# Second spiking layer with 384-column matmuls, its bias added on GpSimd, and another order of first loads

**Profiler page.** How to read it: one execution, slowest core, us unless ns; L and a number is a source line. 1 busy time by engine, 2 the same in 40 slices (tenths; PEclk the granted TensorE clock), 3 DMA queues, 4 the chain that set the end, 5 groups by cost and what they waited for, 6 DMA issues and landing times.

```text
span 577.4 us, 12304 instructions; the slowest of 8 cores (571.1 to 577.4 us)
## 1 busy us (share of the span) xinstructions
PE 558.7 (97%) x3838; PEld 546.5 (95%) x3838; DVE 521.2 (90%) x1703; ACT 367.8 (64%) x927; POOL 313.6 (54%) x492
## 2 busy tenths in 40 slices
PE   6889999999999999999999999999999999999995
PEld 6779999999999999999999999999999999999895
DVE  5648899999999999999999999999999999979776
ACT  2456775777767576776757667775757777675641
POOL 1327746675555567655556766555566655555620
PEclk8779999999999999999999999999999999999998
DMA  8933334423234343313434331333434132121000
GB/s 219 211 86 111 110 110 111 124 64 83 90 110 124 111 124 87 98 51 111 124 110 124 108 105 36 103 118 109 124 110 125 58 80 98 55 69 62 9 8 20
DMA packets 15740, 56.18 MB, mean 97 GB/s; under 512 B 2743, under 2 KB 8252, under 8 KB 12604
## 3 DMA queue, kind: packets, MB, share of 16 engines
q1 hardware_dynamic: 15676, 55.40, 33.9%
HBM read 52.25 MB, written 3.15 MB: 96 GB/s over the span
## 4 chain that ended last, share of the span: by engine, by line
PE 86%; DVE 4%; SPq 3%; DMA 2%; issue 2%; POOL 1%; ACT 1%; POOLq 0%; DVEq 0%
PE f_ps L374 15%; PE f_ps L375 14%; PE f_ps L334 13%; PE f_ps L336 13%; PE lif_ps L420 9%; PE lif_ps L436 7%; PE t_ps L360 4%; PE t_ps L361 4%; SPq L305 2%; DMA xT<-x_cols 2%; PE misc_ps L385 2%; PE f_ps L420 2%; POOL mixed L954 1%; DVE bn L631 1%; PE misc_ps L394 1%
## 5 line engine op out<-in xcount | busy, mean ns | idle before, releaser
L954 POOL TENSOR_TENSOR mixed<-gelu,mixed 128x192 f32<-128x192 f32 x256 | 138.2, 572 | 27.1 <-DVE mixed L774 27.0
L334 PE MATMUL f_ps<-fc_w,xT 96*128 96x196 f32 x512 | 130.5, 336 | 3.9 <-ACT xT L511 2.2
L374 PE MATMUL f_ps<-fc_main,hT_main 128*128 128x192 f32 x512 | 130.0, 335 | 0.6 <-ACT hT_tail L522 0.3
L336 PE MATMUL f_ps<-fc_w,xT 97*128 97x196 f32 x512 | 129.2, 333 | 0.0
L375 PE MATMUL f_ps<-fc_tail,hT_tail 68*128 68x192 f32 x512 | 125.9, 327 | 0.0
L938 POOL TENSOR_TENSOR rstd<-var,minus_half 128x2 f32<-128x2 f32 x32 | 22.4, 701 | 187.4 <-DVE var L705 187.4
L334 PEld LDWEIGHTS f_ps<-fc_w,xT 96*128 96x128 f32 x512 | 90.9, 193 | 5.5 <-ACT gelu L506 2.8
L336 PEld LDWEIGHTS f_ps<-fc_w,xT 97*128 97x128 f32 x512 | 93.1, 193 | 0.0
L375 PEld LDWEIGHTS f_ps<-fc_tail,hT_tail 68*128 68x128 f32 x512 | 91.0, 191 | 0.0
L631 DVE BATCH_NORM_STATS2 bn<-xT 96x6 f32<-96x512 f32 x128 | 79.9, 676 | 11.0 <-DMA xT<-x_cols 11.0
L374 PEld LDWEIGHTS f_ps<-fc_main,hT_main 128*128 128x128 f32 x512 | 84.3, 191 | 4.1 <-issue 3.3
(11 more groups left out here) (103 smaller groups left out, 1131.6 us busy)
## 6 DMA issues: line engine op xcount, KB each, us to landing
xT<-x_cols SPq DMA_DIRECT2D x32, 768.0 KB, 7.4
xs<-x_rows SPq DMA_DIRECT2D x32, 768.0 KB, 4.8
out<-result SPq DMA_DIRECT2D x32, 96.0 KB, 4.3
w_raw<-w_t SPq DMA_DIRECT2D x1, 576.0 KB
u<-w_t SPq DMA_DIRECT2D x1, 384.0 KB
u<-w_t SPq DMA_DIRECT2D x2, 192.0 KB
fc_w<-fc_cat SPq DMA_DIRECT2D x2, 73.5 KB
fc_main<-fc_rows SPq DMA_DIRECT2D x1, 96.0 KB
```

The source lines that it names most:

```text
L334: nc.tensor.matmul(f1_out[p % 2][:, a, :], cols[0:CUT, 0, tile], fc1_w[0:CUT, 0, :], start=True, stop=False)
L336: last = nc.tensor.matmul(f1_out[p % 2][:, a, :], cols[:, 1, tile], fc1_w[:, 1, :], start=False, stop=True)
L374: nc.tensor.matmul(f2_out[p % 2][:, a, :], hT_main[:, tile], fc2_main[:], start=True, stop=False)
L954: last = nc.gpsimd.tensor_tensor(mixed[i % 2][:, j, 0:C].rearrange("p (e u) -> p e u", e=E), gelu[i % 2][:, j, :].rearrange("p (e u) -> p ...
```

**Old kernel.**

- median of 3 runs: 578.65 us (577.47 to 579.06)
- the profiled execution: own time, span of its slowest core: 579.19 us, 577.4 us
- spans of the 8 cores: 571.1 to 577.4 us
- TensorE busy: 558.7 us (97%)
- VectorE busy: 521.2 us (90%)
- ScalarE busy: 367.8 us (64%)
- GpSimd busy: 313.6 us (54%)
- chain that ended last: PE 86%, DVE 4%, SPq 3%, DMA 2%, issue 2%
- second spiking layer's matmuls (L436): 384 with 192 columns
- idle of VectorE ahead of the channel statistics (L631), on DMA: 11.0 us

**Reference program.**

```python
x = x + moe(group_norm(x))        # x: (32, 32, 32, 192); top 2 of 4 experts, 48 hidden each, exact GELU
x = x + spiking(group_norm(x))

def lif_multistep(x):             # over the leading axis, 32 steps
    def step(v, xt):
        v = v + (xt - v) / 2.0
        s = (v - 1.0 >= 0).astype(x.dtype)
        v = v * (1.0 - s)
        return (v, s)
    _, spikes = lax.scan(step, jnp.zeros_like(x[0]), x)
    return spikes

def spiking(x):
    h = jnp.einsum('tbnd,hd->tbnh', x, W1) + b1      # 192 -> 768
    s1 = lif_multistep(h)
    y = jnp.einsum('tbnh,dh->tbnd', s1, W2) + b2     # 768 -> 192
    return lif_multistep(y)
```

**Modification.** In the second spiking layer the high and the low part of w2 move past each spikes block in one matmul of 384 columns, so that an image takes 6 matmuls; their products land in two halves of the accumulator bank. VectorE adds the low half to half of the carry and then the high half to that. The carry (old potential plus whole bias) is computed by GpSimd, which waits for the new potential and signals the carry. At the start, image 0's columns come in two loads, its normalisation is done in four pieces so that fc1 can begin on the first half of the positions, and the constants of fc2 have a semaphore of their own. Image 3's columns and image 1's rows are issued ahead of the spiking weights, whose preparation moves one iteration later. The rows of ones are set by GpSimd. ScalarE's normalisation of image 1 is one slot earlier, and TensorE gets six more dummy matmuls after slot 3 of iteration 0.

```diff
--- before.py
+++ after.py
@@ -139,7 +139,7 @@
         half_b1 = sb("half_b1", [P, M])
         w2_raw = sb("w2_raw", [P, M, C])
         w2_parts = sb("w2_parts", [P, M, 2, C], F32R)
-        half_b2 = sb("half_b2", [P, C])
+        b2_rows = sb("b2_rows", [P, C])
 
 
         xT = [sb(f"xT{r}", [CUT + 1, 2, S]) for r in range(COL_RING)]
@@ -216,10 +216,14 @@
         gn1_out = f2_ps[1][0:CUT, 2 * C:2 * C + 4]
 
         first_in = sem("first_in")
+        fc2_in = sem("fc2_in")
+        first_cols = sem("first_cols")
+        first_xhat = sem("first_xhat")
         second_in = sem("second_in")
         cols_loaded = [sem(f"cols_loaded{r}") for r in range(COL_RING)]
         rows_loaded = [sem(f"rows_loaded{r}") for r in range(ROW_RING)]
         ones_set = sem("ones_set")
+        rows_set = sem("rows_set")
         constants_set = sem("constants_set")
         halved = sem("halved")
         weights_hi = sem("weights_hi")
@@ -258,12 +262,14 @@
         chain_done = sem("chain_done")
         lif2_done = sem("lif2_done")
         y_read = sem("y_read")
+        v2_ready = sem("v2_ready")
+        carry2_ready = sem("carry2_ready")
         result_ready = sem("result_ready")
         stored = [sem(f"stored{r}") for r in range(RES_RING)]
 
         dve_landed = sem("dve_landed")
 
-        FIRST_LOADS, SECOND_LOADS, WARM_UP = 7, 9, 12
+        FIRST_LOADS, FC2_LOADS, SECOND_LOADS, WARM_UP = 5, 5, 6, 12
 
         block = ctx.enter_context(nc.Block())
 
@@ -283,30 +289,35 @@
                     sp.wait_ge(x1_ready, PAIRS * (i - ROW_RING) + PAIRS)
                 sp.dma_start(xs[r][:], x_rows[i]).then_inc(rows_loaded[r], 16)
 
-            load_cols(0)
+            sp.dma_start(xT[0][0:CUT, 0, :], x_cols[0][:, 0, :]).then_inc(first_cols, 16)
+            sp.dma_start(xT[0][0:CUT, 1, :], x_cols[0][:, 1, :]).then_inc(cols_loaded[0], 16)
             for dst, src in (
                 (gmean[:], group_mean),
                 (fc1_w[0:CUT, 0, :], fc1_cat[0:CUT]), (fc1_w[0:CUT, 1, :], fc1_cat[CUT:C]),
                 (fc1_w[CUT:CUT + 1, 1, 0:C], fc1_b),
                 (fc1_w[CUT:CUT + 1, 1, C:CE], router_b.rearrange("(a e) -> a e", a=1)),
-                (ident[:], identity), (gmask[:], group_mask),
             ):
                 sp.dma_start(dst, src).then_inc(first_in, 16)
             load_cols(1)
             load_cols(2)
+            for dst, src in (
+                (ident[:], identity), (gmask[:], group_mask),
+                (fc2_main[:], fc2_rows[0:P]), (fc2_tail[0:TAIL], fc2_rows[P:C]), (fc2_tail[TAIL:TAIL + E], fc2_b),
+            ):
+                sp.dma_start(dst, src).then_inc(fc2_in, 16)
             load_rows(0)
+            load_cols(3)
+            load_rows(1)
             for dst, src in (
-                (fc2_main[:], fc2_rows[0:P]), (fc2_tail[0:TAIL], fc2_rows[P:C]), (fc2_tail[TAIL:TAIL + E], fc2_b),
                 (w1_raw, w1_t[0:P]), (w1_tail_raw[0:TAIL], w1_t[P:C]), (w1_tail_raw[TAIL:P], w1_t[P:C]),
                 (w2_raw, w2_t.rearrange("(m p) c -> p m c", p=P)),
                 (half_b1[:], b1.rearrange("(m p) -> p m", p=P)),
-                (half_b2[:], b2.rearrange("(a c) -> a c", a=1).to_broadcast([P, C])),
+                (b2_rows[:], b2.rearrange("(a c) -> a c", a=1).to_broadcast([P, C])),
             ):
                 sp.dma_start(dst, src, allow_slow_non_contiguous=True).then_inc(second_in, 16)
-            load_rows(1)
 
             for i in range(ITERATIONS):
-                if i + 3 < T:
+                if 4 <= i + 3 < T:
                     load_cols(i + 3)
                 if 2 <= i + 1 < T:
                     load_rows(i + 1)
@@ -323,7 +334,9 @@
         @block.tensor
         def _(pe):
             def fc1(i, p):
-                if p == 0:
+                if i == 0 and p == 0:
+                    pe.wait_ge(first_xhat, 1)
+                elif p == 0 or (i, p) == (0, 2):
                     pe.wait_ge(xhat_ready, i + 1)
 
                 if PAIRS * i + p >= 2:
@@ -432,15 +445,15 @@
                     if m % HALF_M == 0:
 
                         pe.wait_ge(chain_done, chains_before[q] + 2 * n + m // HALF_M + 1)
-                    for part in range(2):
-                        last = nc.tensor.matmul(lif_ps[:, 0:C], spikes[:, m, n, :], w2_parts[:, m, part, :],
-                                                start=m == 0 and part == 0, stop=m == M - 1 and part == 1)
+                    last = nc.tensor.matmul(lif_ps[:, 0:2 * C], spikes[:, m, n, :],
+                                            w2_parts[:, m, :, :].rearrange("p a c -> p (a c)"), start=m == 0,
+                                            stop=m == M - 1)
                 last.then_inc(lif2_done, 1)
 
 
-            def warm_up(count):
+            def warm_up(count, bank=t_ps[1]):
                 for _ in range(count):
-                    nc.tensor.matmul(t_ps[1][:, 0:P], ones[:], ones[:], start=True, stop=True)
+                    nc.tensor.matmul(bank[:, 0:P], ones[:], ones[:], start=True, stop=True)
 
             pe.wait_ge(ones_set, 1)
             warm_up(WARM_UP)
@@ -456,7 +469,7 @@
                     if 0 <= t < T:
                         if slot == 4:
                             if t == 0:
-                                pe.wait_ge(second_in, 16 * SECOND_LOADS)
+                                pe.wait_ge(fc2_in, 16 * FC2_LOADS)
                             transposes(t, 0)
                             transposes(t, 1)
                         elif slot in (5, 6):
@@ -471,11 +484,13 @@
                     if (i, slot) == (-2, 6):
                         warm_up(WARM_UP)
 
-                        pe.wait_ge(ones_set, 2)
+                        pe.wait_ge(rows_set, 1)
                     for q, n in plan["lif2"].get((i, slot), []):
                         lif2(q, n)
                     for q, unit in plan["lif1"].get((i, slot), []):
                         lif1(q, unit)
+                    if (i, slot) == (0, 3):
+                        warm_up(WARM_UP // 2, lif_ps)
                     if (i, slot) in ((T, 8), (T + 1, 2)):
                         warm_up(WARM_UP)
 
@@ -486,7 +501,6 @@
                 if part == 0:
                     act.wait_ge(second_in, 16 * SECOND_LOADS)
                     nc.scalar.activation(half_b1[:], half_b1[:], ACT.Identity, scale=0.5)
-                    nc.scalar.activation(half_b2[:], half_b2[:], ACT.Identity, scale=0.5)
                     nc.scalar.activation(w2_raw, w2_raw, ACT.Identity, scale=0.5).then_inc(halved, 1)
                 elif part == 1:
                     nc.scalar.activation(w1_hi[:], w1_raw, ACT.Identity)
@@ -512,6 +526,15 @@
                                             scale=rstd1[:, g:g + 1])
                 if g == 1:
                     last.then_inc(xhat_ready, 1)
+
+            def normalize_first():
+                act.wait_ge(rstd1_ready, 1)
+                for h in range(2):
+                    for g in range(2):
+                        place = xT[0][0:CUT, g, S // 2 * h:S // 2 * h + S // 2]
+                        last = nc.scalar.activation(place, place, ACT.Identity, bias=shift1[:, g:g + 1],
+                                                    scale=rstd1[:, g:g + 1])
+                    last.then_inc(first_xhat if h == 0 else xhat_ready, 1)
 
             def out_of_psum(t, p):
                 act.wait_ge(hT_written, PAIRS * t + p + 1)
@@ -590,8 +613,10 @@
                     if 4 <= slot <= 6 and 0 <= t < T:
                         out_of_psum(t, slot - 3)
 
-                    earlier = 2 if i == 0 else 0
-                    if slot in (4 - earlier, 5 - earlier) and 0 <= i + 1 < T:
+                    earlier = 3 if i == 0 else 0
+                    if (i, slot) == (-1, 4):
+                        normalize_first()
+                    if slot in (4 - earlier, 5 - earlier) and 1 <= i + 1 < T:
                         normalize(i + 1, slot + earlier - 4)
                     if 0 <= t < T:
                         if slot == 7:
@@ -603,8 +628,8 @@
                         normalize_own(i - 2)
                     for q in plan["high"].get((i, slot), []):
                         high(q)
-                    if slot == 8 and 0 <= i < 3:
-                        weights_high(i)
+                    if slot == 8 and 1 <= i < 4:
+                        weights_high(i - 1)
                     for q, unit in plan["lif1"].get((i, slot), []):
                         potential_inputs(q, unit)
 
@@ -624,7 +649,10 @@
                     dve.wait_ge(dve_landed, landed[name])
 
             def channel_stats(i, g):
-                dve.wait_ge(cols_loaded[i % COL_RING], 16 * (i // COL_RING + 1))
+                if (i, g) == (0, 0):
+                    dve.wait_ge(first_cols, 16)
+                else:
+                    dve.wait_ge(cols_loaded[i % COL_RING], 16 * (i // COL_RING + 1))
                 cols = xT[i % COL_RING]
                 for h in range(2):
```

(52 more changed lines are left out.)

**Predicted.** The prediction took TensorE to bound the body, with VectorE close behind. It counted 8 us from the second layer's matmuls and 6 us from the start, together 14 us: 564.5 us, range 557 to 572.

**After the run.** Slower: a run takes 1.3% more time than it did.

The changed kernel takes 585.56 us (585.14 to 585.93, 4 runs) against 578.06 us: the ratio is 1.0134, with a 95% interval of 1.0108 to 1.016. It is slower by 7.5 us where 14 us less were forecast, and lies outside the range.

A forecast was written before the change was run, and what follows sets the result against it.

The forecast's parts named there:

- TensorE is the bound: Body of the run: TensorE sets the pace, busy 142.99 of 143 us at full clock, VectorE close behind at 138.07.
- VectorE's 3% of idle time: Body: VectorE's 4.93 us idle in 143 would not let all 12.5 us of TensorE's saving through; 8 counted.
- The size of the saving: Second spiking layer: six 384-column matmuls take about 1.0 us instead of 1.40, at most 12.5 us over 32 images.
- VectorE's exchange of the carry for a second sum: Second spiking layer: VectorE loses a carry of 0.355 us and gains a sum of about that size.
- The 16.3 us per image behind its idle time of 0.56 us: Body: VectorE's idle time, 4.93 us in 143, is about 0.56 us per image of 16.3 us.
- The price of GpSimd's add: Second layer's carry: GpSimd's added instruction may slow VectorE a little; an add estimated at 0.57 us from neighbours.
- its way to a slower kernel: Body: VectorE held through each GpSimd add needs 0.77 us more per image, about 585 us without start gain; slower 0.04.
- The start: Start: earlier image 0, image 3's columns no longer late, dummy matmuls perhaps keeping the clock; 6 of about 11 us counted.

**Why the prediction was wrong.**

**The main cause.** The prediction expected a faster kernel and got a slower one, 585.6 us against 578.1. GpSimd's new add for the carry was put between the expert mixing and the "halves", its partial sums for the second group norm, which VectorE needs next; GpSimd took them up in the order of its program. In every second image the last halves came 0.47 us later, VectorE waited 1.16 us for them instead of 0.20, and a pair of images took 33.50 us instead of 33.23. In the tail (from the last image's expert weights to the end) the same place lengthened an idle time of TensorE from 1.35 to 1.82 us, and on six of the eight cores, the slowest among them, the clock then fell to half. Moving this one call behind the halves brought the changed kernel from 585.6 to 578.15 us, level with the kernel before (ratio 1.0001). The second layer put alone into the kernel before cost 1.3%, all of the loss; the new start put in alone cost 0.1%, hardly clear of noise (ratio 1.0014, 1.0 to 1.0028).

**"TensorE is the bound": the step that failed first.** It rested on TensorE busy for 142.99 of 143 us. With half of the second layer's matmuls left out of the kernel before, 0.7 us per image and more than the change takes, a pair stayed at 33.22 us. With 0.34 us per image, 0.68 per pair, taken from VectorE instead, a pair fell by 0.23 us to 32.99 us. So VectorE, busy for 138.07 of 143 us, set the pace, with something close behind it (likely TensorE; not isolated). That GpSimd is in the loop is seen from the late halves; the rest of the loop (weights, mix, halves, sums, statistics, next image's weights) is read from the programs and the timeline. VectorE's 3% of idle time were no room to spare: from 107 to 536 us it waited 8.0 us in all for results of fc2, a little each time, and still 7.3 us when TensorE's work was cut. The Trainium skill ("Perfetto Trace Analysis", section "Identifying the Most-Contended Engine") says that matmul busy share is no good measure of how near TensorE is to its limit, while occupancy is fair for the other engines; this case agrees, as TensorE, busy for all but 0.01 of 143 us, could be given 3.7 us of idle time without any effect on the pace.

**The size of the saving: mis-sized.** Twelve matmuls in 1.40 us were to become six in 1.0 us, by 384 columns at 2.4 GHz. The six took 1.15 us, 0.19 us each. At most 32 x 0.25 = 8 us could have come of it, not 12.5, and since TensorE did not set the pace, hardly any of it reached the body: even with the carry moved a pair took 33.15 us, 0.08 us less than before. VectorE's exchange of the carry for a second sum was sized rightly, at 0.34 to 0.36 us each. The 16.3 us per image behind its idle time of 0.56 us were 16.6 us, which changes little.

**The price of GpSimd's add: right engine, wrong question.** The prediction asked how much the add would slow VectorE, as work beside it, and its way to a slower kernel was VectorE held up for the length of each add. Its figure of about 585 us is close to what came, but by coincidence: it had no place for an order of instructions or a late wait. With the second layer alone VectorE's own busy time was 520.8 us against 521.2, and the same add behind the halves cost nothing in the body. What had to be asked is who waits for what comes after the add in GpSimd's program. The two engines do get in each other's way: VectorE's x1n<-x1T,x1n, with two inputs from SBUF, took 1.13 us beside the sums of halves, and 0.73 us where it met the end of the carry and the start of the first sum. The clearest rows are in the tail of the kernel before: over 128 columns it took 1.02 us beside a sum of halves and 0.29 us with GpSimd idle. The Trainium skill ("SBUF — State Buffer", section "Who interferes with whom") states this case, a VectorE instruction with two SBUF inputs against a GpSimd instruction that reads SBUF, and the trace agrees; but it is not where the loss in the body came from.

**The start: the gain came and was lost at once.** The prediction counted 6 us from an earlier image 0, image 3's earlier columns and a kept clock. On the slowest core images 2 and 3 had their expert weights 9.0 and 8.0 us earlier and the clock stood at 1.00 from 23 to 49 us. What it overlooked is that the preparation of the spiking weights went one iteration later, and that TensorE's first matmul of the spiking layers waits for all of it: 4.85 us of waiting and then half clock, after which 1.0 us of lead was left. With this wait moved to the first use of those weights, image 4 came at 79.0 us instead of 85.7 and the changed kernel fell by 7.4 us, to 578.16 us.

**What stays open.** With the carry moved, the time from image 31 to the end of the span is still 45.0 us against 43.3 (42.8 to 43.9 on the eight cores before). The timeline of the end shows about 1.2 us of it: the second sum adds 0.38 us ahead of the new potential for each of the last two images, and VectorE's next two updates of the first layer's potentials, now beside GpSimd's carry, take 1.41 us instead of 1.02. No run tested this. Why the clock fell on some cores and not on others after the same 1.82 us is open too. The changed kernel was not run with both edits at once.

**What to carry to other kernels.**

Two engines that are 97% and 100% busy are two suspects: before an engine is called the bound, look at the loop that repeats, at which wait ends last in it, and ask whether the period would shrink if the engine had less to do; leaving half of a matmul group out answers it in one run. Work moved to a half-idle engine costs by its place in that engine's order: put it behind what the pacing engine waits for. When preparation is moved later, find the first wait on its semaphore, and let it guard only the instructions that use the data.

**What the runs showed that was not expected.**

- Six fp32r matmuls of 384 columns, each with a 128x128 weight load, took 1.15 us (0.19 us each), twelve of 192 columns 1.40 us, and 256 columns 0.12 us each: doubling the columns behind one weight load saved 18%, not 29%.
- At one place in the tail TensorE idled 1.82 us in the three kernels with the carry ahead of the halves (changed, second layer alone, wait moved), and on 12 of their 24 cores the granted clock then fell to half (0.62 over the 4 us from 542 us on the changed kernel's slowest core). In the five kernels where it idled 1.33 to 1.36 us there, the clock stayed at 1.00 on all 40 cores.
- GpSimd's 128x192 add took 0.59 us beside VectorE's channel statistics, which read one input, and 0.91 us beside VectorE's instructions with two inputs from SBUF.
